# VectorE makes the squares' low part ahead of the in-place product

### What does this kernel compute?

```python
x0 = h = inputs                               # (1024, 32, 64)
for i in range(2):
    z = jnp.einsum('bhd,bmd->bhmd', h, x0).reshape(batch, H * M, dim)
    out = jnp.einsum('bcd,oc->bod', z, Ws[i]) + bs[i][None, :, None]
    out = jax.nn.relu(out)                    # 128 rows
    if i == 0:
        h = out[:, :64, :]
        finals.append(out[:, 64:, :])
    else:
        finals.append(out)
return jnp.sum(jnp.concatenate(finals, axis=1), axis=-1)
```

### What was edited?

In VectorE's loop over the items `low_squares` now stands between `low_place` of the item before and `place_products` of the same item; until now it stood behind `place_products`. The two meet at item 0 of chunks 2 to 14; at item 0 of chunk 1 there is no in-place product. (`square_weights` runs at one item only, at which there is no `low_squares`.)

```diff
                 if in_place[before]:
                     low_place(before)
+                if ORDER[n - 3][0] == 0 and ORDER[n - 3][1] > 1:
+                    low_squares(ORDER[n - 3][1])
                 if in_place[item]:
                     place_products(item)
                 if item == (1, 0, 1):
                     square_weights()
-                if ORDER[n - 3][0] == 0 and ORDER[n - 3][1] > 1:
-                    low_squares(ORDER[n - 3][1])
                 if (layer, i) == (1, 2) and c > 0:
                     sums1(c - 1)
```

### Where does the old version spend its time?

The page is one execution under the profiler, slowest core; times in us unless marked ns, Lnnn a source line. Parts: engine busy times, 40 slices in busy tenths (PEclk is TensorE's granted clock), DMA queues, the critical chain, the costliest instruction groups (busy, mean ns, idle before and its releaser), DMA issues.

```text
span 265.8 us, 3076 instructions; the slowest of 8 cores (263.0 to 265.8 us)
## 1 busy us (share of the span) xinstructions
PE 252.3 (95%) x905; PEld 171.0 (64%) x905; DVE 230.3 (87%) x204; ACT 234.5 (88%) x486; POOL 235.0 (88%) x84
## 2 busy tenths in 40 slices
PE   1899889999999999999999999999999999999994
PEld 1344456675866768586776758586775858577772
DVE  1529988899999999999999999999999999988951
ACT  3657999999999989999899999999899999988921
POOL 1452999999999999999999999999999999998980
PEclk9999999999999999999999999999999999999998
DMA  6995518274662728365471838457380746052000
GB/s 141 320 281 200 119 35 205 118 164 192 133 225 63 223 92 183 153 147 208 108 248 33 186 140 176 179 121 239 78 236 42 179 179 152 6 113 55 0 0 10
DMA packets 12593, 37.76 MB, mean 142 GB/s; under 512 B 1440, under 2 KB 2016, under 8 KB 10784
## 3 DMA queue, kind: packets, MB, share of 16 engines
q1 hardware_dynamic: 12272, 37.20, 50.4%
q10 hardware_dynamic: 224, 0.23, 0.4%
q0 software_dynamic: 80, 0.13, 0.3%
HBM read 21.73 MB, written 0.10 MB: 82 GB/s over the span
## 4 chain that ended last, share of the span: by engine, by line
PE 60%; ACT 19%; DVE 11%; issue 5%; DMA 3%; SPq 0%; POOL 0%; ACTq 0%; DVEq 0%
PE out L596 16%; PE out L583 11%; PE out L582 11%; PE out L615 11%; ACT zh L286 7%; DVE z L455 6%; ACT out L304 5%; DMA p_sb<-w 3%; PE out L526 2%; PE out L618 2%; PE out L602 2%; PE out L601 2%; ACT p_ps L316 2%; ACT zh L289 2%; ACT r L322 2%
## 5 line engine op out<-in xcount | busy, mean ns | idle before, releaser
L391 POOL TENSOR_TENSOR zl<-z,zh 128x1536 fp32r<-128x1536 f32 (+2 forms) x70 | 224.0, 3228 | 10.7 <-ACT zh L286 9.4
L455 DVE TENSOR_TENSOR z<-p_ps,q_sb 128x1536 f32<-128x1536 f32 (+1 forms) x63 | 121.6, 1931 | 7.8 <-PE out L596 5.5
L286 ACT ACTIVATE zh<-z 128x1536 fp32r<-128x1536 f32 (+2 forms) x70 | 95.3, 1370 | 8.5 <-DVE z L455 8.5
L582 PE MATMUL out<-zh,w1h 128*128 128x512 f32 x185 | 73.5, 397 | 0.0
L583 PE MATMUL out<-zh,w1l 128*128 128x512 f32 x185 | 73.1, 395 | 0.0
L615 PE MATMUL out<-zl,w1h 128*128 128x512 f32 x185 | 61.4, 439 | 0.7 <-POOL zl L391 0.7
L615 PEld LDWEIGHTS out<-zl,w1h 128*128 128x128 f32 x185 | 34.7, 188 | 17.5 <-issue 8.9
L596 PE MATMUL out<-z,w0f 128*128 128x512 f32 x98 | 44.3, 592 | 0.0
L583 PEld LDWEIGHTS out<-zh,w1l 128*128 128x128 f32 x185 | 34.8, 188 | 8.6 <-issue 0.2
L582 PEld LDWEIGHTS out<-zh,w1h 128*128 128x128 f32 x185 | 34.8, 188 | 8.4 <-issue 0.3
L304 ACT ACTIVATE out<-out,small_sb 64x64 f32<-64x64 f32 x128 | 35.3, 275 | 0.4
(11 more groups left out here) (59 smaller groups left out, 197.0 us busy)
## 6 DMA issues: line engine op xcount, KB each, us to landing
q_sb<-spread SPq DMA_DIRECT2D x14, 1280.0 KB, 8.6
p_sb<-h SPq DMA_DIRECT2D x60, 256.0 KB, 3.9
w1f<-w SPq DMA_DIRECT2D x4, 256.0 KB, 9.5
q_sb<-spread SPq DMA_DIRECT2D x1, 768.0 KB, 8.4
q_sb<-spread SPq DMA_DIRECT2D x1, 512.0 KB, 9.3
p_sb<-w SPq DMA_DIRECT2D x2, 128.0 KB, 6.9
p_sb<-w SPq DMA_DIRECT2D x1, 256.0 KB, 7.0
p_sb<-picks ACTq DMA_DIRECT2D x1, 160.0 KB, 3.0
```

What stands on the lines that cost most here:

```text
L286: nc.scalar.activation(zh[:, slot(item), some], z[:, slot(item), some], ACT.Copy).then_inc(zh_ready, 1)
L391: nc.gpsimd.tensor_tensor(zl[:, slot(item), some], z[:, slot(item), some], zh[:, slot(item), some].bitcast(F32), ALU.subtract).then_inc(zl ...
L455: nc.vector.tensor_tensor(z[:, slot(item), 0:n], p.unsqueeze(1).to_broadcast([P, n, N]), q[:, 0:n], ALU.mult).then_inc(z_ready, 1)
L582: nc.tensor.matmul(bank(item), wh[j], zh[:, slot(item), j], start=opens(item, j), stop=False)
```

### What were the times without the change?

| | before |
|---|---|
| timed, median of 3 | 266.98 us (266.5 to 267.07) |
| profiled execution, its own time | 267.64 us |
| span of the profile's slowest core | 265.8 us |
| TensorE busy | 252.3 us, 95% |
| VectorE busy | 230.3 us, 87% |
| ScalarE busy | 234.5 us, 88% |
| GpSimd busy | 235.0 us, 88% |
| granted TensorE clock of the cores | 0.997 to 1.0 |

### What was expected?

The prediction saw time lost in TensorE's waits for the squares' low part, with ScalarE's delay and GpSimd capping the gain. Perhaps four and a half pairs at 0.2 us, about 0.9 us, gave 266.0 us against 266.98; range 264.3 to 267.5 us.

### Faster or slower?

Run time went down by 0.77%.

| | before | after |
|---|---|---|
| timed, median | 266.85 us (266.3 to 267.07) | 264.71 us (264.34 to 265.10) |
| ratio, after to before | | 0.9923, 95% interval 0.9911 to 0.9934 |
| profiled execution, its own time | 267.64 us | 264.44 us |
| span of the slowest core | 265.8 us | 262.6 us |
| from the first squares matmul (L625) to the last, range over the 8 cores | 197.34 to 197.51 us | 195.20 to 195.32 us |

The changed kernel is 0.77% faster, about 2.1 us. One execution of it, with one die at a granted clock of 0.82, is left out. The spans of the two slowest cores differ by 3.2 us, but 1.3 us of that stands already at the first squares matmul (35.38 and 34.07 us), before the change acts, and differs by as much between cores of one execution. The last row of the table is free of it: 2.1 us.

What follows compares the result with a forecast made beforehand.

Steps and rivals of the forecast that it cites:

- TensorE loses 7.5 us in 12 waits for the squares, up to 0.9 us each.: Between 60 and 240 us; the low part ends one 0.69 us product earlier, so most of each wait should go.
- ScalarE would lose 0.45 us at an even chunk and 0.2 us at an odd one.: ScalarE's rounding of the in-place product: the product ends at about 157.07 us, not 156.33; ScalarE took it up at 156.55.
- The term of the even chunk: ScalarE's loss of about 0.45 us in the stretch shown, as the in-place product is delayed by 0.74 us.
- So 0.2 us are won per pair.: VectorE's next product, released near 157.1 instead of 157.49 us, would give 0.4 us; ScalarE's lateness allows about 0.2 us.
- ScalarE's slack of 0.69 us: ScalarE's wait ahead of its rounding at 159.82 us, claimed as its slack per pair of chunks, with little else.
- Nothing is won while GpSimd works without a gap, from 35.70 us for 68.44 us.: GpSimd caps the gain; later it idles about half a microsecond ahead of a group of four, leaving perhaps 4.5 winning pairs.
- The way to a slower kernel: ScalarE's new waits, 0.65 us per pair, delay GpSimd's rounding 0.3 us per pair; about 268 us; chance of slower 0.19.

### Why was the prediction right, and where its sizes were off?

The forecast was 266.0 us (264.3 to 267.5), faster; the kernel took 264.71 us. The direction and the range held, and so did the mechanism: TensorE is released earlier, and what ScalarE loses takes part of that back. The expected gain of 1.0 us was half of the 2.1 us measured. ScalarE's delay at an even chunk was put too large and the gain of a pair too small, and the step that GpSimd lets nothing be won early on failed.

**The main cause.** TensorE waited for the squares' low part at the end of layer 0 of each chunk, and at the odd chunks (those whose layer 0 is closed) this wait stood in the loop that sets the time of a pair of chunks. With the low part made one 0.69 us product earlier, TensorE's idle time ahead of the squares matmul went from 0.89 to 0.48 us at the odd chunk, 0.41 us less, and the pair went from 30.39 to 29.97 us, 0.42 us less. (At the even chunk it went from 0.40 to 0.28 us, but the chain before passes that wait by.) From the first squares matmul to the last 197.4 us became 195.3. The waits behind it in the loop went with it: VectorE's for TensorE (4.5 to 0.4 us between 60 and 240 us) and ScalarE's for VectorE's product (4.4 to 0.2 us). This is read from the traces of the two kernels, in each of which all eight cores agree to 0.2 us. The trace before also speaks against a gain from the new order on VectorE and ScalarE alone: from the squares matmul at 142.17 us to 157.47 TensorE worked without a gap, VectorE's product at 157.49 waited for it, and ScalarE's rounding at 159.82 for that product; and ScalarE's copies into `a_ps`, which the change frees earlier, waited for it nowhere. The test with TensorE's wait put back alone was run only at a reduced clock, where the kernel took 277.71 us against 277.49 us of the kernel before and where no variant stood apart; at full clock the cause isn't confirmed by a run.

**TensorE loses 7.5 us in 12 waits for the squares, up to 0.9 us each.** That these waits bound the kernel was right. Their size was read too high: some 0.24 us of each is idle time that this weight load also shows where it waits for nothing (with the change at 49.24, 64.37 and 94.25 us), and only the odd chunks' waits were in the chain.

**ScalarE would lose 0.45 us at an even chunk and 0.2 us at an odd one.** The term of the even chunk was mis-sized: it loses 0.20 us there, and 0.23 us at the odd chunk. (The prediction's own figures give 157.07 - 156.55 = 0.52 us, not 0.45.) The sum took VectorE's place in time from the trace before and moved only the product. But at the even chunk VectorE had itself been late: before, it came to the low part of the in-place product 0.34 us after ScalarE had released it (154.70 to 155.04 us), since it was still at the product before; after the change it comes 0.04 us behind (152.73 to 152.77). Part of that lateness came from waits for TensorE, as the 0.26 us ahead of VectorE's product at 147.37. A delay that comes from the wait which the change removes must be taken out of the sum too.

**So 0.2 us are won per pair.** Measured 0.42 us. The sum set ScalarE's slack of 0.69 us against the 0.45 us alone; with both of its delays, 0.65 us, it would have left 0.04 us, so that it came out at half of what was measured, and not near nothing, is luck. Measured, both delays are 0.43 us, and ScalarE's next rounding starts 0.75 us sooner behind the copy ahead of it (1.27 us from 158.55 to 159.82 before, 0.52 us from 156.77 to 157.29 after). These two give 0.32 us; most of the rest of the 0.42 us is spread over ScalarE's other steps, 0.05 us or less in each. ScalarE has 29.5 us of work in a pair before and after, and its idle time fell from 0.86 to 0.43 us. The loop now closes over ScalarE and VectorE's low part, squares and product (0.69 + 0.74 + 0.69 us), and TensorE no longer stands in it; of the product's 0.69 us, 0.42 us reach the end. That ScalarE's new wait is what keeps the rest is argued from the chain. With ScalarE's copy put ahead of the rounding, the kernel took 279.13 us against 279.22 before at a reduced clock, which leaves it open at full clock.

**Nothing is won while GpSimd works without a gap, from 35.70 us for 68.44 us.** This step failed. By the fifth squares matmul, at about 94 us, 0.67 us had been won on one core (60.85 us from the first to the fifth before, 60.18 after). GpSimd had a queue of work, so it showed no gap, but it did not set the pace: it does its 9 instructions of a pair in 29.3 to 29.6 us, and a pair took 30.4. After the change its gapless stretch is longer still, 83.68 us. The question was who waited for GpSimd, and the trace before answered it: TensorE's weight loads, for 2.2 us in 4 places of the whole span, and GpSimd's share of the chain was 0%. It wasn't far off, though: after the change the chain of one core of eight runs over GpSimd up to 78.6 us. Whether that holds the early gain down was not tested.

**The end.** The last pair before the fields run out, from item 0 of chunk 11 to that of chunk 13, took 30.53 us before and 30.51 after on one core, so nothing is won there, and the last pair, from item 0 of chunk 12 to that of 14, took 0.14 us longer (29.85 and 29.99 us); this was not in the sum.

**The way to a slower kernel** (ScalarE's two new waits are not taken up by its slack): 0.43 us of new delay in a pair against the 0.69 us of idle time that went. It did not happen.

### What carries over to other kernels?

When an engine makes two results one after the other, ask which of its readers has no other work at that moment, and make that one's first; here TensorE's squares stood ahead of ScalarE's rounding, which had 0.86 us of idle time in a pair of chunks. To size such an exchange, recompute the start times of the whole loop and not only of the two instructions, since lateness seen in the trace can come from the very wait that is removed. An engine without gaps isn't the bound if hardly anybody waits for it: compare its work in a period with the period.

### What did the runs show of the hardware?

The same kernel, the one before the change, took 266.85 us on the chip of the first measurement and 277.5 to 291.5 us in the medians on the five others, where TensorE's granted clock was reduced. The clock isn't lowered evenly. One core with a mean of 0.96, in stretches of 2 us (PE, PEld, DVE, ACT, POOL busy, granted clock, DMA share, GB/s), in the kernel in which TensorE waits for the product as well:

```profile
124.00:126.00 2.00, 2.00 (x6) 0.86 (x5) 2.00 (x3) 2.00 (x4) 1.96 (x2) 1.00 0.35 143
126.00:128.00 2.00, 2.00 (x7) 1.15 (x6) 1.43 (x3) 1.62 (x3) 2.00 (x2) 0.90 0.00 0
128.00:130.00 2.00, 2.00 (x9) 1.66 (x8) 2.00 (x2) 1.74 (x4) 2.00 (x1) 0.81 0.01 4
130.00:132.00 2.00, 2.00 (x10) 1.66 (x9) 2.00 (x2) 1.96 (x6) 1.76 (x2) 0.85 0.81 190
132.00:134.00 2.00, 2.00 (x10) 1.63 (x9) 1.71 (x2) 1.98 (x14) 2.00 (x1) 1.00 0.94 197
```

The clock falls to 0.81 and comes back to 1.00, once in each chunk of about 15.5 us from 60 to 230 us on this core. Other dies stay at 0.81 for longer: one core with a mean of 0.85 had 0.81 in most stretches. The Trainium skill, in "TensorE: Matmul & The Clock Gate", section "Seeing it yourself", describes a peak-current limiter that takes a whole die to 13/16 of the clock once a third core on it runs dense matmuls, and holds it there while the load lasts. The trace agrees with the size, 0.81, but not with the holding: here the clock came and went with the chunk's rhythm, and in the two profiles of the first measurement it stayed at 0.997 to 1.0, though another execution there had one die at 0.82.

At a mean of 0.95 the pair of chunks took 31.0 to 31.8 us on most cores, whichever order VectorE had, and TensorE's idle time ahead of the squares matmul differed by 0.08 us a place between the two orders on the two cores compared, with ScalarE's copy moved ahead in both (0.24 us a place at full clock: 0.63 before, 0.38 after). So TensorE's wait for the squares has less to give when TensorE itself is slower, and this gain may not show on such a chip; the changed kernel by itself was not timed on one.
